# Routing of a mixture of experts in three portions instead of two, with the first table and fetches in the attention's block

## The diff under test

The mixture is routed in three portions of 16, 8 and 8 tiles. The first two are routed within the attention, as is the table of the first 17 slots; the sends of these portions are issued one tile at a time at given steps of the attention. Weights of two slots and rows of three are fetched at that block's end, into room of the attention that is free by then. The third portion is routed between the first ten slots, with its sends behind the returns of slot 6, and the late table follows in slots 10 to 14. Six blocks of rows instead of five are mixed before the last slots have returned.

```diff
-FRONT_AT = 3
-SENDS = (14, 17)
+FRONT_AT = 2
...
+                sp.wait_ge(xt_mm, BATCH * BB)
+                sp.wait_ge(rope_mul, BATCH * NR)
+                sp.wait_ge(LF.tab_a, TAB_A)
+                for j in range(WROOM):
+                    W.fetch_weights(nc, sp, dr, j)
+                for h in range(2):
+                    sp.wait_ge(LF.sent[h], 16 * 2 * SIZES[h])
+                for j in range(XROOM):
+                    W.fetch_rows(nc, sp, dr, j)
...
+                    if r == COUNT2_AT:
+                        if s == 1:
+                            LF.logits(nc, dve, 1, START[1], START[2], 1, len(TURNS) + len(TURNS2), lg_b)
+                            LF.biased(nc, dve, 1, 2)
+                        if s == 2:
+                            LF.best(nc, dve, 1, 0, SIZES[1])
+                            LF.lead(nc, dve, 1)
+                        if s == 3:
+                            LF.find(nc, dve, 0, 4)
+                        if s == 4:
+                            LF.find(nc, dve, 4, SIZES[1])
+                            LF.experts(nc, dve, 1)
+                        if s == 5:
+                            LF.marks(nc, dve, 1)
                         if s == 6:
-                            LF.gates(nc, dve, 0)
-                    if r == KT - 1 and s == 2:
-                        LF.row_stats(nc, dve, 3)
-                    if r == KT - 1 and s == 3:
-                        LF.variances(nc, dve, 3)
+                            LF.both_marks(nc, dve, 1)
+                    if r == COUNT2_AT + 1:
+                        if s == 0:
+                            LF.read_counts(nc, dve, 1, tot_b(1), rank_b(1))
+                        if s == 1:
+                            LF.from_start(nc, dve, 1)
+                            LF.scan(nc, dve, 1, 0, 1)
+                        if s == 2:
+                            LF.scan(nc, dve, 1, 1, SCANS[1])
+                        if s == 3:
+                            LF.rows_of(nc, dve, 1)
+                        if s == 4:
+                            LF.chosen_rows(nc, dve, 1)
+                            LF.gates(nc, dve, 1)
+                        if s == 5:
+                            LF.positions(nc, dve, 1)
+                            LF.advance(nc, dve, 1)
+                        if s >= 6:
+                            LF.first_slots(nc, dve, s - 6)
+                    if r == KT - 1:
+                        if s < 2:
+                            LF.first_slots(nc, dve, 2 + s)
...
-                    k = r - 2 * BPT - 1
-                    if 0 <= k < BPT:
-                        apply(b, BPT + k)
+                    if r == 2 * BPT + 1:
+                        for k in range(BPT):
+                            apply(b, BPT + k)
...
+                def paced(h, steps, between):
+
+                    for i in range(SIZES[h]):
+                        r, s = steps[i * len(steps) // SIZES[h]]
+                        if i in between:
+                            between[i]()
+                        pool.wait_ge(pt_mm, BACK * NP + firstp[r] + s + 1)
+                        LF.send(nc, pool, dr, h, range(START[h] + i, START[h] + i + 1))
+
+                steps = [(r, s) for r in range(SECOND_AT, KT) for s in range(pairs[r])]
+                begin, middle = steps.index((SECOND_AT, 2)), steps.index((COUNT2_AT + 1, 7))
+
                 for b in range(BATCH):
                     load(b)
                     if b == BACK:
                         LF.power(nc, pool, 0)
                         LF.power(nc, pool, 1)
                     for i in range(BB):
-                        F.pool(nc, pool, b * BB + i, S)
-                        if b == BACK and i == 0:
+                        if b == BACK and i == 2:
                             LF.power(nc, pool, 2)
-                        if b == BACK and i == 2:
                             pool.wait_ge(W.cleared, 16)
                             LF.placed(pool, 0)
-                            LF.send(nc, pool, dr, 0, range(0, SENDS[0]))
-                            LF.power(nc, pool, 3)
-                            LF.send(nc, pool, dr, 0, range(SENDS[0], SENDS[1]))
+                            paced(0, steps[begin:middle], {7: lambda: F.pool(nc, pool, BACK * BB + 2, S)})
+                            LF.placed(pool, 1)
+                            paced(1, steps[middle:], {SIZES[1] - 1: lambda: LF.power(nc, pool, 3)})
+                        else:
+                            F.pool(nc, pool, b * BB + i, S)
...
+PORTIONS = 3
+SIZES = (BT, BT // 2, BT // 2)
+START = (0, BT, BT + BT // 2)
 ORDER = list(range(TILES))
-SIZES = (BT + BPT, BT - BPT)
-START = (0, SIZES[0])
 MOST = SIZES[0]
-CHUNKS = ((0, 8), (8, 16), (16, 20), (20, 28), (28, 32))
+KNOWN = SIZES[0] + SIZES[1]
+CHUNKS = ((0, 8), (8, 16), (16, 24), (24, 28), (28, 32))
 STEPS_AT = [1 + sum(2 * (b - a) + 3 for a, b in CHUNKS[:c]) for c in range(len(CHUNKS) + 1)]
-PARTS = ((0, 16, 2), (16, 20, 3), (20, 28, 4), (28, 32, 5))
+PARTS = ((0, 16, 2), (16, 24, 3), (24, 28, 4), (28, 32, 5))
 PAD = 16
 RS = 256
 RW = D + 3
 CAP = BATCH * SEQ
 BLOCKS = NE * CAP // RS
-FIRST = (SIZES[0] * P * 2 - NE * (RS - 1) + RS - 1) // RS
-EARLY = SIZES[0] * P * 2 // RS + NE - 1
+FIRST = (KNOWN * P * 2 - NE * (RS - 1) + RS - 1) // RS
+EARLY = KNOWN * P * 2 // RS + NE - 1
...
+WROOM = 2
+XROOM = 3
 TRASH = ITEMS * RS
-CHOICE_AT = [sum(2 * n + 9 for n in SIZES[:h]) for h in range(BATCH + 1)]
+CHOICE_AT = [sum(2 * n + 9 for n in SIZES[:h]) for h in range(PORTIONS + 1)]
 SCANS = [(n - 1).bit_length() for n in SIZES]
-ARR_AT = [sum(9 + k for k in SCANS[:h]) for h in range(BATCH + 1)]
-TURNS = [(0, 1, 2), (3, 4, 5), (6, 7, 8), (9, 10, 11), (12, 13, 14), (15, 16, 17), (18, 19)]
-SECOND_LOGITS = 5
-ONE_READ = 15
+ARR_AT = [sum(9 + k for k in SCANS[:h]) for h in range(PORTIONS + 1)]
+TURNS = [(0, 1, 2), (3, 4, 5), (6, 7, 8), (9, 10, 11), (12, 13, 14), (15,)]
+TURNS2 = [(0, 1, 2), (3, 4, 5), (6, 7)]
+TURNS3 = [(0, 1), (2, 3), (4, 5), (6, 7)]
 LOGITS_AT = FRONT_AT + len(TURNS)
 COUNT_AT = LOGITS_AT + 1
-TAB_A = 19
-TAB_B = 22
-MIX_AT = 31
-SOON = SIZES[0] // BPT
+SECOND_AT = 11
+COUNT2_AT = SECOND_AT + 2
+TURN3_AT = 1
+COUNT3_AT = TURN3_AT + 7
+TAB_A = 18
+TAB_B = 23
+MIX_AT = EARLY + 3
+SOON = KNOWN // BPT
...
+    def fetch_rows(self, nc, sp, dr, j):
+        row = nc.values_load(self.slot_u[0:1, 1, j:j + 1], engines=[mybir.EngineType.SP], min_val=0, max_val=BLOCKS * P,
+                             skip_runtime_bounds_check_because="the table points at one of the blocks or at the spare one")
+        sp.dma_start(self.xs[j % XRING].rearrange("p s d -> p (s d)"),
+                     dr["d_xs"].rearrange("(r s) d -> r (s d)", s=2)[bass.ds(row, P), :]).then_inc(self.xs_in[j % XRING], 16)
...
+    def advance(self, nc, dve, h):
+        so_far = self.W.table[:, T_CAP] if h == 0 else self.base[:, :]
+        dve.wait_ge(self.arr, ARR_AT[h + 1])
+        nc.vector.tensor_tensor(self.base[:, :], so_far, self.totals(h), ALU.add).then_inc(self.based, 1)
...
+    def first_slots(self, nc, dve, part):
+        table, tab_a, n = self.W.table, self.tab_a, FIRST
+        total, over, least, cum, capped, offset = self.total, self.over, self.least, self.cum, self.capped, self.offset
+        past, pick, at, value, which, where, slot_u = self.past, self.pick, self.at, self.value, self.which, self.where, self.W.slot_u
+        if part == 0:
...
-        LAST_TURNS = SIZES[1] // BPT
-        mix_at = [MIX_AT + 3 * i // 2 for i in range(SOON)]
+        mix_at = [MIX_AT + 5 * i // 4 for i in range(SOON)]
...
-                sp.wait_ge(tab_a, TAB_A)
-                for j in range(2):
+                for j in range(WROOM, WRING):
                     weights(j)
-                sp.wait_ge(F.sent[0], 16 * 2 * SIZES[0])
-                for j in range(2):
-                    rows(j)
-                for j in range(2, WRING):
-                    weights(j)
-                for j in range(2, FIRST):
+                for j in range(XROOM, XRING):
                     rows(j)
                 for j in range(WRING, ITEMS):
                     if j == FIRST:
                         sp.wait_ge(tab_b, TAB_B)
                     weights(j)
+                    if XRING <= j + XLEAD < FIRST:
+                        rows(j + XLEAD)
                     if j == FIRST:
-                        sp.wait_ge(F.sent[1], 16 * 2 * SIZES[1])
+                        sp.wait_ge(F.sent[2], 16 * 2 * SIZES[2])
                         for i in range(FIRST, FIRST + XLEAD):
                             rows(i)
                     if j >= FIRST and j + XLEAD < ITEMS:
                         rows(j + XLEAD)
-                    if j == MIX_AT + 1:
+                    if j == EARLY + XLEAD:
...
-                F.placed(pool, 1)
-                F.send(nc, pool, dr, 1, range(START[1], TILES))
 
                 def power(n):
                     pool.wait_ge(fstep, (n + 1) * FSTEPS)
```

(114 more changed lines are left out.)

335 lines of the change are left out of this document (185 added, 150 removed).

## The computation

```python
x = x + _layernorm(_L1_attn_ref(_layernorm(x), Wq, Wk, Wv, Wo))      # causal, softmax(q k / sqrt(128)) v, Wo
x = x + _layernorm(_L1_ffn_ref(_layernorm(x), router_W, router_b, ...))

def _L1_ffn_ref(x, router_W, router_b, ln_g, ln_b, W1, b1, W2, b2):
    logits = x @ router_W + router_b
    w, idx = jax.lax.top_k(logits, 2)
    w = jax.nn.softmax(w, axis=-1)
    gates = jnp.einsum('bske,bsk->bse', jax.nn.one_hot(idx, 8), w)
    xhat = (x - mean(x)) * jax.lax.rsqrt(var(x) + EPS)
    h = xhat[:, :, None, :] * ln_g + ln_b                            # for each expert
    a = gelu(h @ W1[e] + b1[e])
    y = a @ W2[e] + b2[e] + x
    return jnp.einsum('bseh,bse->bsh', y, gates)
```

## The kernel as it stood

| | |
|---|---|
| time, median of 3 runs | 2145.13 us (2141.76 to 2148.75) |
| the profiled execution's own time | 2146.31 us |
| its span | 2144.4 us |
| mean granted TensorE clock | 0.916 |
| busy share of PE, DVE, ACT, POOL | 83%, 69%, 46%, 42% |
| TensorE's idle time before the routing transposes after the attention, longest | 11.0 us, waiting for DVE |
| TensorE's waits for fetched rows in the slots | 6.5 us in two, the longest 4.7 us |

### One profiled run, no edit

The page is one execution under the profiler, slowest core; times in us unless marked ns, Lnnn a source line. Parts: engine busy times, 40 slices in busy tenths (PEclk is TensorE's granted clock), DMA queues, the critical chain, the costliest instruction groups (busy, mean ns, idle before and its releaser), DMA issues. The chain is left out here.

```text
span 2144.4 us, 37641 instructions
## 1 busy us (share of the span) xinstructions
PE 1772.6 (83%) x13932; PEld 1337.8 (62%) x13932; DVE 1482.4 (69%) x3451; ACT 980.8 (46%) x2151; POOL 907.5 (42%) x622
## 2 busy tenths in 40 slices
PE   3788888888559999889999669984799779978993
PEld 2677777777435666456665547653688567767883
DVE  5678778778477777377775568888778776864234
ACT  2454455554314555525556435442333244325664
POOL 3556556556223555514555225554000220165644
PEclk9999999999758999969999879997899989998997
DMA  5111112111100000000000013327800000016763
GB/s 172 66 65 75 60 65 76 60 66 75 34 8 1 1 2 1 1 1 1 1 2 1 1 59 96 92 73 193 183 1 1 1 1 1 5 40 189 210 219 118
DMA packets 78469, 124.11 MB, mean 58 GB/s; under 512 B 11824, under 2 KB 43440, under 8 KB 77776
## 3 DMA queue, kind: packets, MB, share of 16 engines
q1 hardware_dynamic: 73744, 112.31, 16.9%
q0 software_dynamic: 4544, 9.41, 1.3%
HBM read 59.19 MB, written 28.94 MB: 41 GB/s over the span
## 5 line engine op out<-in xcount | busy, mean ns | idle before, releaser
L1047 POOL TENSOR_TENSOR mb_psum<-mb_pt 128x1024 f32<-128x1024 f32 x112 | 267.0, 2387 | 316.1 <-ACT mb_pt L1027 315.1
L1027 ACT ACTIVATE mb_pt<-mb_stb 128x1024 f32<-128x1024 f32 x256 | 249.2, 1021 | 149.1 <-PE mb_stb L1128 148.6
L915 DVE TENSOR_REDUCE mb_mxp<-mb_p1b 128x1 f32<-128x512 f32 x352 | 231.4, 685 | 68.2 <-PE mb_p1b L1112 64.1
L351 DVE TENSOR_TENSOR ma_tr<-ma_pbank,ma_cs 128x512 f32<-128x512 f32 x256 | 161.7, 684 | 90.3 <-PE ma_pbank L66 80.8
L488 ACT ACTIVATE ma_e<-ma_sbank,ma_mx 128x80 f32<-128x80 f32 x512 | 120.7, 386 | 97.5 <-DVE ma_mx L358 97.5
L2313 PE MATMUL mc_pv<-mc_pt,mc_v 128*128 128x256 f32 x544 | 147.6, 396 | 17.6 <-DVE mc_pt L2116 17.5
L1112 PE MATMUL mb_p1b<-mb_ks,mb_qs 96*128 96x512 f32 x352 | 153.4, 481 | 6.2 <-DVE mb_qs L908 2.8
L439 POOL TENSOR_TENSOR ma_qt<-ma_tr,ma_swp 128x512 f32<-128x512 f32 x64 | 82.5, 1291 | 168.8 <-DMA ma_swp<-ma_tr 168.6
L1128 PE MATMUL mb_stb<-mb_qs,mb_ks 98*128 98x512 f32 x512 | 145.0, 405 | 0.8 <-ACT mb_pt L1027 0.8
L1139 PE MATMUL mb_pvb<-mb_pt,mb_v 128*32 128x256 f32 x2048 | 137.8, 387 | 0.0
L1480 POOL TENSOR_TENSOR mb_hh<-mb_hh,mb_gb 128x512 f32<-128x512 f32 x64 | 95.3, 1496 | 99.3 <-DVE mb_hh L1497 69.5
(11 more groups left out here) (405 smaller groups left out, 4757.8 us busy)
## 6 DMA issues: line engine op xcount, KB each, us to landing
ma_swp<-ma_tr SPq DMA_DIRECT2D x256, 128.0 KB, 2.0
md_wslot<-d_weights SPq DMA_DIRECT2D x39, 516.0 KB, 3.6
d_xs<-mw_blank SPq DMA_DIRECT2D x1, 16899.0 KB, 72.8
mb_gb<-b_gates SPq DMA_DIRECT2D x64, 256.0 KB, 3.3
md_xs<-d_xs SPq DMA_DIRECT2D x39, 131.0 KB, 3.0
md_work<-d_ret SPq DMA_DIRECT2D x8, 512.0 KB, 5.6
mg_X<-x SPq DMA_DIRECT2D x4, 512.0 KB, 9.8
ma_cs<-cs SPq DMA_DIRECT2D x1, 2048.0 KB, 9.6
```

The lines of the kernel that those rows point to most:

```text
L351: nc.vector.tensor_tensor(tr[:, G % TRS, part, :, :], pbank[:, i % 2, :].rearrange("p (c t) -> p c t", c=2), cs[:, b // 2, part, None, :]. ...
L915: nc.vector.tensor_reduce(mxp[:, r // NCH, r % NCH:r % NCH + 1], pass_bank(r), AXX, ALU.max).then_inc(p1_max, 1)
L1027: nc.scalar.activation(pt[:, T % RING, :, :].rearrange("p (b h) q -> p b (h q)", b=2), stb[:, 2 * (i % 2):2 * (i % 2) + 2, :], ACT.Exp, sc ...
L1047: nc.gpsimd.tensor_tensor(psum[:, n % SUMS, :, :], pt[:, T % RING, :, :], pt[:, (T + 1) % RING, :, :], ALU.add).then_inc(summed, 1)
```

## Measured

Change in run time: +0.39%.

With the change the kernel takes 2152.7 us (median of 26 runs, 2144.77 to 2160.98); the kernel before, measured beside it, takes 2144.31 us (26 runs). The ratio is 1.0039, with a 95% interval of 1.0029 to 1.0050: the change makes the kernel slower by some 8 us.

A forecast was written before the change was run, and what follows sets the result against it. Bounds: the way from the attention to the first slot, then 39 slots bound by TensorE. Gains of 6.5 us at the first slot, 3 among the slots and 4 at the end sum to 13.5 us: 2132 us, range 2119 to 2146.

The forecast's parts named there:

- The first slot: From the attention to slot 0: first table and three row fetches move into the attention; slot starts at about 1936, 6.5 us gained.
- GpSimd's queue of sends: At the attention's end: 16 sends, 20 us, a power behind them; queue ends some 8 us after the last product.
- the longer attention: In the attention: VectorE gets about 11 us more work, 5 charged; last product moves from 1915.70 to about 1921.
- The slots: Among the 39 slots, bound by TensorE at 3.89 us each: routing and stalls against the old backlog, net gain 3 us.
- 4 us of routing: Among the slots: the third portion adds some 4 us of TensorE work.
- 5 to 7 us of stalls: Near slot 18: returns held back 20 us by the sends, and with them row and weight fetches; charged 5 to 7 us.
- the backlog of sends in the kernel before: Among the slots before the change: a backlog of 24 sends, said to cost rather more than the new stalls.
- The burst: Among the slots: the third portion's 16 sends in one burst hold back returns by 20 us, felt near slot 18.
- The end: After results are loaded: two blocks of rows remain to be mixed instead of three, about 4 us less.
- The strongest way to the other side: Slots stalled 15 us rather than 6, attention 12 us longer rather than 5: about 2147 us, no gain; no separate chance given.

## Looking back

### Why the prediction was wrong

The forecast was 2132 us, 13.5 us less, with a range up to 2146; measured were 2152.7 us against 2144.31, 8.4 us more. To a kernel slower by more than 0.3% it gave a chance of 0.09. A slot is one batch of 256 sorted rows that goes through an expert; they come every 3.89 us when nothing waits.

| term, us | forecast | measured in the trace |
|---|---|---|
| first slot, counted from the second sequence's load | 6.5 gained | 5.6 gained |
| slots 0 to 33 | 3 gained | 6.7 lost |
| slot 33 to the end | 4 gained | 7.6 lost |

**The first slot.** The step said that the block's end would be bound by GpSimd's queue of sends, that the attention's last product would move to about 1921, that GpSimd's queue would end 8 us behind it, and that the first slot would come another 7 us later, at 1936 instead of 1942.5. The product moved to 1922.1, GpSimd's queue ended 8.0 us behind it (1930.2), and the slot started 4.9 us later, at 1935.05. The mechanism was right. The price of the longer attention was too low: of an estimated 11 us of added VectorE work 5 were charged. VectorE was busy 7.6 us longer and the attention took 8.3 us more, counted from the second sequence's load. In one stretch of 20 us VectorE ran 94 instructions instead of 44, and TensorE was busy 16.05 us instead of 19.41. That the sum came out within 1 us is in part luck: about 3 us too little for the attention, about 2 too much for the way from the end of GpSimd's queue to the slot.

**The slots.** This is one of the two steps that failed. For the new kernel the prediction set 4 us of routing and 5 to 7 us of stalls, and it took the backlog of sends in the kernel before to cost rather more, about 13 us if the net gain is to be 3. The routing was about right: 4.9 us above the pace in slots 3 to 11. The old stalls were overpriced: slots 0 to 33 had 7.6 us above the pace in all. The new stall was priced too low: 9.5 us, of which TensorE stood still for 7.1, and behind that idle time its granted clock was 0.50 for 3 us and more, which cost the other 2.2. So slots 0 to 33 took 140.3 us against 133.6.

The burst was named, and even the place near slot 18. What was missing is that it makes two waits, one hidden behind the other. Slot 17 is the first that needs rows of the third portion; the 16 sends end at 2004.9, land at 2008.2, and its transposes start at 2010.81. With the portion routed two slots earlier this wait is gone, but slot 18 waits for its weights instead: these stand in SyncE's queue behind row fetches that wait for returns, and the returns stand behind the sends on GpSimd. The ratio to the kernel before was 1.0037, where the change has 1.0039. Asking for rows two slots later in that order, alone, changed nothing (1.0038). Both together brought slots 0 to 33 down to 130.7 us and the kernel to 0.9994 of the one before. That these slots then were 2.9 us shorter than before, where 3 had been forecast, is luck: the forecast had stalls in them, and this kernel has none.

**The end.** This is the other step that failed, and by more. The prediction saw only that two blocks instead of three remain to be mixed, 4 us less. From the load of the last results to the end it did take 19.6 us instead of 23.7, but that load came 28.3 us behind slot 38's transposes instead of 20.2. What was left out is that results can be read back only when slot 30 has been returned, not slot 26, while the loads stand one slot nearer to that return than before. SyncE waited 9.9 us for it instead of 4.7, with the weights of slot 36 behind the loads. These weights came 12.7 us behind those of slot 35, took 7.58 us beside four result loads, and held ScalarE up for 8.3 us (4.3 before); six mixes then fell among the last slots. The last five slots and the end took 75.9 us against 68.3.

With five mixes, and the loads and mixes a slot later, they took 71.2 us, and the same edits on top of the two changes to the slots gave 70.8 us and a ratio of 0.9978. The kernel before, with its loads and mixes four slots later, took 67.9 us there and lost no time (0.9992), so it isn't their place by itself that costs. It has its loads and mixes at the same slots as the kernel that took 71.2, but its loads wait for slot 26.

**The main cause** of the outcome is work that the change put, out of the gap, into queues that run in order: sends in front of returns, fetches that wait for returns in front of weights, and result loads in front of weights. It is most of the 6.7 us lost in slots 0 to 33 and of the 7.6 at the end, which are more than the 5.6 that the first slot gained. With all of it reordered (the third portion routed two slots earlier, near row fetches, five mixes with the loads a slot later) the ratio fell from 1.0039 to 0.9978, a faster kernel than before, and the intervals are far apart. The part of the slots is shown by the time as well: with both its waits taken away the ratio fell from 1.0039 to 0.9994, and the intervals are apart. The part of the end is shown by the traces alone: 4.5 and 4.7 us in two pairs of kernels. The time moved the same way in both (0.9994 to 0.9978, 1.0039 to 1.0032), each time within the intervals.

**The strongest way to the other side** was said to be slots stalled for 15 us rather than 6 and an attention 12 us longer rather than 5, about 2147 us. Both went that way, to 9.5 and 8.3 us, but not as far. The 7.6 us lost at the end stood in no rival, and the range, up to 2146, had no room for them.

What stays open: of the 7.6 us at the end, 4.7 went with the loads a slot later and one mix fewer, and 3.3 are the difference between waiting for slot 30 and for slot 26 (71.2 against 67.9 us; the kernel that has 67.9 is itself 0.4 below the one before). How the 4.7 divide between the order of the loads, their contention with the weights and the sixth mix wasn't taken apart. Nor was it tried to shorten the attention's own 8.3 us, or to spread the third portion's sends over more slots.

### What to carry to other kernels

When work is moved out of a gap, write down for each engine and each queue what will stand behind it, and what waits for that in turn: a queue that runs in order passes a wait on to work that doesn't need it. If taking one wait away changes nothing, look for the next one behind it before giving the theory up; here two changes that didn't show in the time alone were worth 9 us together. A step that makes more results known early also makes them complete later, so count from the return that they wait for, not only how many blocks are left behind the last slot.

### What the runs showed of the hardware

A send or a return by an indirect transfer occupies GpSimd for 0.96 us and comes every 1.26 us, so a slot's two returns take 2.5 of its 3.89 us, and a backlog shrinks by only 1.4 us a slot (worked out from these numbers). After the burst that ended at 2004.9, returns were issued without a break until 2030.2. A slot's weights took 3.6 us to land in the median of the slots, 3.87 us behind five row fetches, and 7.58 us beside four loads of results.

TensorE's granted clock was 0.50 behind the 7.1 us for which it stood still before slot 17, and two products took 1.06 us instead of 0.59. The wait cost 2.2 us more than its own length.

One small exponential of the third portion stands between the slots. ScalarE's timeline after the change:

```profile
1969.49 0.47 ACT L3100 ACTIVATE md_a<-md_bk,md_wslot 128x256 f32<-128x256 f32 x1 [0.39 <-PE md_bk L3357]
1969.98 1.28 ACT L2806 ACT_TABLE_LOAD   x1
1971.28 0.21 ACT L2806 ACTIVATE mw_ex<-mw_df 128x8 f32<-128x8 f32 x1
1971.51 1.28 ACT L3100 ACT_TABLE_LOAD   x1
1972.80 0.47 ACT L3100 ACTIVATE md_a<-md_bk,md_wslot 128x256 f32<-128x256 f32 x1
```

It costs two loads of activation tables, 1.28 us each, one for the exponential and one back, and keeps ScalarE from the next slot's activation for 2.8 us in all. The Trainium skill, page "ScalarE: Activation LUTs", section "What ACT_TABLE_LOAD costs", has the load at about 1283 ns, and this trace agrees; the drain of about 1380 ns that it adds to each switch isn't seen here, where table load, exponential and the second load follow one another within 0.1 us.
